# A decoder layer on one core: the adapter matrix in 64 columns with rows copied by transfers, and the softmax sums at another place

## The chip, the core and the metric

The kernel runs on one core of a Trainium2 chip: TensorE (PE in the rows; its weight loads PEld), VectorE (DVE), ScalarE (ACT), GpSimd (POOL) and SyncE (SP), which issues the transfers. The metric is device time in microseconds of one execution. Before the change the median of three runs is 644.62 us (642.24 to 644.95).

## The reference, cut to what matters

Three sublayers, each followed by a layer norm, over x of 32 × 64 rows of 512:

```python
x = _layernorm(x + _L0_attn_ref(x, w_gate, w_up, w_down))   # gated MLP, half of the values zeroed
x = _layernorm(x + _L0_xattn_ref(x, ctx_4096, ctx_4096))    # autocorrelation attention
x = _layernorm(x + _L0_ffn_ref(x, W, b, A, Bmat, LiMEs))    # linear layer with a mixed adapter

# inside _L0_xattn_ref: correlations of 64 delays, the 8 largest picked
w, idx = jax.lax.top_k(corr.transpose(0, 1, 3, 2), topk)
w = jax.nn.softmax(w, axis=-1)

# inside _L0_ffn_ref (RANK 32, 8 experts)
H = jnp.einsum('btd,od->bto', x, W) + b
z = jnp.einsum('btd,dr->btr', x, A)
delta_slice = jnp.einsum('bar,er->bae', z[:, anchors], LiMEs)
# logits from H and delta_slice, each over the largest magnitude of the whole batch
p_mix = jnp.einsum('bte,er->btr', weights_full, LiMEs)
delta = jnp.einsum('btr,ro->bto', z * p_mix, Bmat) * scaling
return H + delta
```

## The kernel before

The rows are cut into 16 tiles of 128. A first phase does the gated MLP tile by tile. A second phase, of which the change speaks, takes the tiles through the attention and the linear layer in a software pipeline: iteration m (m = 2 to 18, eight of them in a hardware loop of two rounds of four) holds work of four tiles. The order of each engine is written out by hand, and the engines meet through semaphores.

In a full iteration TensorE does, in order: `correlation` of tile m−1 (lines 752 and 753), `turn_weights` (a transpose, line 734), `spectra` of tile m, the rest of the linear layer of tile m−4 (`ffn_h_low`, line 792), `turn_x2` (transposes of the normalised rows of tile m−3, line 761), `weight_spectra` (three_rows, line 444), `ffn_h_high` (line 787), `ffn_z` (line 774: z of tile m−3, 8 matmuls), `long_spectra` of tile m+1 (line 444 again), `ffn_d` (line 801: z against the expert vectors) and `delayed_sum` (line 809). `long_spectra` is left out from m = 15 on, since no tile is left. In m = 17 z comes right behind `delayed_sum` and ahead of `ffn_h_high`; in m = 18 `last_z_and_first8` (lines 819 to 827) alternates z's matmuls with products that make only the first eight columns of the linear layer.

Matrix products are made of two halves in a reduced format, high and low, so that a product is high·high + high·low + low·high. The adapter matrix A has 32 columns. It is held in `was`, two tiles of 128 columns: in the first, columns 0 to 95 hold A's high part three times and columns 96 to 127 its low part (made by GpSimd, line 1778); in the second, columns 0 to 95 hold the high part and the rest is zero. One product with 128 columns so gives z in rows 0 to 31, again in 32 to 63 and 64 to 95, and the part from A's low half in 96 to 127. ScalarE copies it twice (`copy_z`): to `zt` for line 801, and to `z_all` for the tail. In the tail, z is multiplied by the mix of the experts (`mix_z`), and the four groups of 32 rows meet four groups of rows of `wbs`, the matrix that leads back to 512 columns: its high part, its low part (rows 32 to 63), and its high part twice more.

VectorE in a full iteration: the statistics of the second layer norm, `delay_peaks` (the 8 largest of each of 8 stretches of 64 correlations), `split_weights`, `delay_shifts` (peaks less the largest, then all correlations less the largest), `split_x2` (low half of the turned rows; waits for ScalarE's copy of them), two weight products (line 1219), `delay_picks` (the sum of the 8 exponentials, its reciprocal, then 8 picks) and the cross product (line 1210), for which the next iteration's `correlation` waits. ScalarE in the same iteration: the copy of the turned weights, the second norm (line 1568), the copies of the linear layer's result (`hraw`) and of the turned rows (`x2th`), the two exponentials, and the copies for the next tiles. SP issues the transfers one after another.

Of the kernel before, what the change touches and what calls it, by code (L numbers as in the profile page):

```python
# [37 lines left out]
P = 128  # L38
# [3 lines left out]
NT = 16  # L42
# [37 lines left out]
FFT_LOADS, SMALL_LOADS = 2, 9  # L80
# [21 lines left out]
def build(nc, x, xT, ctx_in, w_gateT, w_upT, w_downT, w_ffnT, b_ffn, a_ffn, b_mat, limes, limesT,  # L102
          dft, idft_c, idft_o, ident_in, expert_ids, block_mask, bit_f, bit_i, out):
    es = ExitStack()
    with es:
# [130 lines left out]
        ps_last_z = ps[:, 5, 0:P]  # L236
# [76 lines left out]
        z_kept = sem("z_kept")  # L313
        ds_done = sem("ds_done")
# [142 lines left out]
        def _(sp):  # L457
# [82 lines left out]
            sp.dma_start(lime_t[:], limesT).then_inc(small_in, 16)  # L540
# [10 lines left out]
            for m in range(NT - PLAIN + 1, NT):  # L551
                serve(m, m % PLAIN)
            for g in range(NT):
                if g == NT - 1:
                    sp.wait_ge(tout_last, 1)
                else:
                    sp.wait_ge(tout_ready, g + 1)
                sp.dma_start(out[g], tout[:, g % BATCH]).then_inc(stored[g % BATCH], 16)
# [5 lines left out]
        def _(pe):  # L564
# [158 lines left out]
            def iteration2(m, q, a, b, c, d, beside=None):  # L723
# [40 lines left out]
                def ffn_z():  # L764

                    if isinstance(m, int) and m == 3:
                        pe.wait_ge(ffn_hi, 3)
                        pe.wait_ge(ffn_lo, 2)
                        pe.wait_ge(preset, 7)
                    pe.wait_ge(x2t_hi, m - 2)  # L770
                    pe.wait_ge(x2t_lo, m - 2)
                    for k in range(KD):
                        for half in range(2):
                            mm = nc.tensor.matmul(ps_small[:, 0:P], lhsT=was[half][:, k], rhs=x2t[half][:, k],  # L774
                                                  start=(k == 0 and half == 0), stop=(k == KD - 1 and half == 1))
                    mm.then_inc(z_done, 1)
# [18 lines left out]
                def ffn_d():  # L795

                    if isinstance(m, int) and m == 3:
                        pe.wait_ge(small_in, 16 * SMALL_LOADS)
                    pe.wait_ge(z_copied, m - 2)
                    pe.wait_ge(z_kept, m - 2)  # L800
                    nc.tensor.matmul(ps_small[:, P:P + E], lhsT=zt[:], rhs=lime_t[:], start=True, stop=True).then_inc(ds_done, 1)
# [11 lines left out]
                def last_z_and_first8():  # L813
# [4 lines left out]
                    for k in range(KD):  # L818
                        nc.tensor.matmul(ps_last_z, lhsT=was[0][:, k], rhs=x2t[0][:, k], start=(k == 0), stop=False)
                        for half in range(2):  # L820
                            nc.tensor.matmul(ps_first8, lhsT=x2t[0][:, k], rhs=wfs[half][:, k, 0:E], start=(k == 0 and half == 0), stop=False)
                    pe.wait_ge(x2t_lo, NT)
                    for k in range(KD):
                        mm = nc.tensor.matmul(ps_last_z, lhsT=was[1][:, k], rhs=x2t[1][:, k], start=False, stop=(k == KD - 1))
# [122 lines left out]
        def _(dve):  # L947
# [232 lines left out]
            def iteration2(m, q, a, b, c, d):  # L1180
# [46 lines left out]

                def delay_shifts():
                    steps.settle()
                    wait(dve, wgt_ready, m - 1)  # L1230
                    steps.did(nc.vector.tensor_tensor(shift8[:], top8[:], peak.to_broadcast([P, TOPN, TOPN]), ALU.subtract))
                    steps.did(nc.vector.tensor_tensor(shifted[:], corr, peak.to_broadcast([P, TOPN, L]), ALU.subtract))

                def delay_picks():
# [3 lines left out]
                    steps.did(nc.vector.reciprocal(rden[:], den[:]))  # L1238
                    wait_apart(dve, exp_done, m * 2)
# [23 lines left out]
                if b:  # L1263
                    delay_peaks()
                if c and not (isinstance(m, int) and m == 2):
                    split_weights()
                if last_weights:
                    norm2_stats()
                if b:
                    delay_shifts()  # L1270
                if d and b:
# [12 lines left out]
                if isinstance(m, int) and m == NT:  # L1284

                    dve.wait_ge(wb_hi, 1)
                    nc.vector.tensor_tensor(wbs[R:2 * R], wb_raw[R:2 * R], wbs[R:2 * R].bitcast(F32), ALU.subtract).then_inc(wb_lo, 1)
# [95 lines left out]
            def mix_z(j):  # L1383

                dve.wait_ge(mix_done, j + 1)
                z = batch(z_all, j).rearrange("r g (a two) -> r (g a) two", two=2)
# [38 lines left out]
        def _(act):  # L1425
# [137 lines left out]
            def iteration2(m, q, a, b, c, d):  # L1563
# [11 lines left out]

                def exps():

                    begin = (m - 1) * DELAY_STEPS
                    act.wait_ge(delay_step, begin + TOPN + 1)
                    nc.scalar.activation(exp8[:], shift8[:], ACT.Exp).then_inc(exp_done, 1)  # L1580
                    act.wait_ge(delay_step, begin + TOPN + 2)
# [8 lines left out]
                def copy_z():  # L1590
                    act.wait_ge(z_done, m - 2)
                    wait(act, ds_done, m - 3)
                    z = ps_last_z if isinstance(m, int) and m == NT + 2 else ps_small[:, 0:P]
                    nc.scalar.copy(zt[:], z).then_inc(z_copied, 1)
                    nc.scalar.copy(row_of(z_all, m - 3), z).then_inc(z_kept, 1)
# [12 lines left out]
                if d:  # L1608
                    apply_norm2()
                    if not (isinstance(m, int) and m == 3):  # L1610
# [70 lines left out]
        def _(pool):  # L1681
# [61 lines left out]
            def iteration2(m, q, a, b, c, d):  # L1743
# [32 lines left out]
                if isinstance(m, int) and m == 2:  # L1776
                    pool.wait_ge(ffn_hi, 2)
                    low(was[0][:, :, 3 * R:], wa_raw[:], was[0][:, :, 0:R]).then_inc(ffn_lo, 1)
# [21 lines left out]
            nc.gpsimd.memset(was[1][:, :, 3 * R:].bitcast(F32), 0.0).then_inc(preset, 1)  # L1800
# [128 lines left out]
```

## Time and profile before

| | us |
|---|---|
| median of 3 runs | 644.62 (642.24 to 644.95) |
| the profiled execution | 646.12 |
| its span | 644.2 |
| TensorE busy | 612.1 (95%) |
| VectorE busy | 495.1 (77%) |
| ScalarE busy | 310.3 (48%) |
| GpSimd busy | 225.1 (35%) |

The span runs from the first to the last instruction; the execution's own time is 1.9 us longer. The second phase has the span from about 405 to 608 us, the tail what follows. A matmul's recorded duration holds its way through the array, so starts, not durations, tell how fast matmuls follow each other.

### The profile page before, as it was taken

How to read it: one execution, taken by the hardware profiler on the slowest of the kernel's cores; microseconds unless marked ns; L12 is line 12 of the kernel's file. 1: busy time of each engine (PE TensorE's matmuls, PEld its weight loads, DVE VectorE, ACT ScalarE, POOL GpSimd, SP SyncE). 2: the span in 40 equal slices, each digit the busy share in tenths (PEclk: the TensorE clock that was granted, in tenths of full speed). 3: DMA queues.
4: the chain of work that ended last, by engine and by line, in shares of the span. 5: the costliest groups of instructions: out<-in, count | busy, mean ns of one | idle time of the engine just before them, and what ended most of it. 6: DMA issues, size and time to landing. Idle time of an engine off the chain costs nothing.

```text
span 644.2 us, 10587 instructions
## 1 busy us (share of the span) xinstructions
PE 612.1 (95%) x3098; PEld 474.2 (74%) x3098; DVE 495.1 (77%) x1378; ACT 310.3 (48%) x521; POOL 225.1 (35%) x293
## 2 busy tenths in 40 slices
PE   8999899999999999999999988879999999998885
PEld 7777788888888888888888876746776667764552
DVE  5687787687687687687687678888888898887376
ACT  6755643553553553553553555344454554533226
POOL 1561111111111111111111104757677687754335
PEclk9999999999999999999999999989999999999878
DMA  8610001001001001001001025554434434230006
GB/s 358 209 47 2 17 17 34 17 18 34 16 16 33 16 16 33 16 16 33 16 16 33 1 60 159 153 158 115 115 100 128 118 98 125 71 99 0 1 1 261
DMA packets 23668, 44.71 MB, mean 69 GB/s; under 512 B 5233, under 2 KB 6129, under 8 KB 23633
## 3 DMA queue, kind: packets, MB, share of 16 engines
q1 hardware_dynamic: 23632, 44.30, 23.2%
q8 instruction: 15, 0.25, 0.2%
q14 instruction: 21, 0.16, 0.1%
HBM read 23.31 MB, written 4.19 MB: 43 GB/s over the span
## 4 chain that ended last, share of the span: by engine, by line
PE 76%; DVE 12%; ACT 4%; issue 3%; DMA 3%; POOL 1%; SPq 1%; DVEq 0%; POOLq 0%; ACTq 0%
PE ps L432 16%; PE ps L433 16%; PE ps L434 16%; PE ps L787 5%; PE ps L809 5%; PE ps L752 4%; PE ps L444 4%; PE ps L631 3%; PE ps L774 2%; ACT side L1479 2%; PE ps L792 2%; PE ps L761 2%; DMA x_all<-w_upT_dram 1%; DVE x_all L1102 1%; PE ps L734 1%
## 5 line engine op out<-in xcount | busy, mean ns | idle before, releaser
L1479 ACT ACTIVATE side<-mag,search 128x1376 int8<-128x1376 f32 x64 | 92.4, 1444 | 79.2 <-DVE search L968 41.1
L1689 POOL TENSOR_TENSOR stl<-x_all,sth 128x512 fp32r<-128x512 f32 x15 | 20.2, 1346 | 169.5 <-ACT sth L1444 152.9
L432 PE MATMUL ps<-wdh,sth 128*128 128x512 f32 (+1 forms) x176 | 72.2, 410 | 2.4 <-ACT sth L1472 1.3
L433 PE MATMUL ps<-wdl,sth 128*128 128x512 f32 (+1 forms) x176 | 69.7, 396 | 0.0
L434 PE MATMUL ps<-wdh,stl 128*128 128x512 f32 (+1 forms) x176 | 69.3, 394 | 0.0
L432 PE MATMUL ps<-wgh,sth 128*128 128x512 f32 (+1 forms) x180 | 68.2, 379 | 0.5 <-issue 0.5
L432 PE MATMUL ps<-wuh,xsh 128*128 128x512 f32 (+1 forms) x180 | 68.2, 379 | 0.0
L433 PE MATMUL ps<-wgl,sth 128*128 128x512 f32 (+1 forms) x180 | 67.0, 372 | 0.0
L434 PE MATMUL ps<-wuh,xsl 128*128 128x512 f32 (+1 forms) x180 | 66.8, 371 | 0.0
L434 PE MATMUL ps<-wgh,stl 128*128 128x512 f32 (+1 forms) x180 | 66.7, 371 | 0.0
L433 PE MATMUL ps<-wul,xsh 128*128 128x512 f32 (+1 forms) x180 | 66.6, 370 | 0.0
L1071 DVE TENSOR_TENSOR stl<-ps,sth 128x512 fp32r<-128x512 f32 (+1 forms) x48 | 28.7, 601 | 45.3 <-ACT sth L1472 29.9
L1469 ACT CAST sth<-ps 128x512 fp32r<-128x512 f32 (+1 forms) x48 | 24.5, 515 | 67.4 <-PE ps L631 67.3
L1689 POOL TENSOR_TENSOR xsl<-x_all,xsh 128x512 fp32r<-128x512 f32 x16 | 20.6, 1285 | 94.8 <-ACT xsh L1436 94.8
L752 PEld LDWEIGHTS ps<-ic,cross 128*128 128x128 f32 x256 | 30.6, 196 | 14.7 <-DVE cross L1210 8.0
L432 PEld LDWEIGHTS ps<-wdh,sth 128*128 128x128 f32 (+1 forms) x176 | 33.1, 188 | 9.6 <-issue 2.4
L434 PEld LDWEIGHTS ps<-wdh,stl 128*128 128x128 f32 (+1 forms) x176 | 33.1, 188 | 8.0
L432 PEld LDWEIGHTS ps<-wgh,sth 128*128 128x128 f32 x180 | 33.9, 188 | 5.8 <-issue 0.9
L432 PEld LDWEIGHTS ps<-wuh,xsh 128*128 128x128 f32 x180 | 33.8, 188 | 5.8
L433 PEld LDWEIGHTS ps<-wdl,sth 128*128 128x128 f32 (+1 forms) x176 | 33.2, 189 | 6.4
L434 PEld LDWEIGHTS ps<-wgh,stl 128*128 128x128 f32 x180 | 33.8, 188 | 5.5
L433 PEld LDWEIGHTS ps<-wul,xsh 128*128 128x128 f32 x180 | 34.0, 189 | 5.3
(231 smaller groups left out, 1510.0 us busy)
## 6 DMA issues: line engine op xcount, KB each, us to landing
vhat<-vhat SPq DMA_DIRECT2D x32, 256.0 KB, 3.7
x_all<-xT_dram SPq DMA_DIRECT2D x16, 256.0 KB, 2.6
x_all<-x_dram SPq DMA_DIRECT2D x16, 256.0 KB, 2.7
cx<-ctx_in_dram SPq DMA_DIRECT2D x16, 256.0 KB, 2.8
khat<-vhat SPq DMA_DIRECT2D x32, 128.0 KB, 2.0
khat<-vhat SPq DMA_DIRECT2D x64, 64.0 KB, 2.0
out_dram<-tout SPq DMA_DIRECT2D x16, 256.0 KB, 2.2
x_all<-w_gateT_dram SPq DMA_DIRECT2D x4, 688.0 KB, 6.0
```

What stands on the lines that cost most here:

```text
L432: nc.tensor.matmul(out_ap, lhsT=a[0], rhs=b[0], start=start, stop=False)
L433: nc.tensor.matmul(out_ap, lhsT=a[0], rhs=b[1], start=False, stop=False)
L434: return nc.tensor.matmul(out_ap, lhsT=a[1], rhs=b[0], start=False, stop=stop)
L444: mm = nc.tensor.matmul(banks[row], lhsT=a[u][half], rhs=b[v][half], start=k == 0, stop=k == 2)
L631: mm = nc.tensor.transpose(st_bank(n - 1, r)[0:rows(k), j * P:(j + 1) * P], cand[:, k * P:k * P + rows(k)], ident[:])
L752: mm = nc.tensor.matmul(ps_corr[:, j * P:(j + 1) * P], lhsT=cross[:, 1 - p, h, j * P:(j + 1) * P], rhs=ic[:, h], start=(h == 0), stop=(h = ...
L787: nc.tensor.matmul(ps_h, lhsT=x2t[0][:, k], rhs=wfs[half][:, k], start=(k == 0 and half == 0), stop=False)
L809: mm = nc.tensor.matmul(ps_sum[row * L:(row + 1) * L], lhsT=io[:, 2 * row + h], rhs=spec[:, row, h], start=(h == 0), stop=(h == 1))
L1071: last = nc.vector.tensor_tensor(flat[1], st_bank(t, r)[:, 0:(full - k0) * P], flat[0].bitcast(F32), ALU.subtract)
L1469: last = nc.scalar.copy(st[0][:, k0:full].rearrange("p k t -> p (k t)"), st_bank(t, r)[:, 0:(full - k0) * P])
L1479: nc.scalar.activation(side[:], mag[:, p], ACT.Sign, bias=thr[:], scale=-1.0, accum_out=balance[:]).then_inc(balanced, 1)
L1689: return nc.gpsimd.tensor_tensor(out_ap, raw, hi.bitcast(F32), ALU.subtract)
```

## The change

`was` is used with 64 columns: A's high part in 0 to 31, its low part in 32 to 63 (zero in the second tile). z comes out in 64 rows. `lime_t` is loaded into 64 rows by two transfers, and line 801's product runs over 64 rows. The tail's groups of rows 64 to 95 and 96 to 127 are copied from rows 0 to 31 by transfers that SP issues, two when z of twelve tiles is kept and two when all sixteen are; `mix_z` waits for them. The low part of `wbs` moves to rows 96 to 127 to match. Apart from that, VectorE's `delay_shifts` and `delay_picks` are cut into four pieces that stand in another order, and ScalarE's first exponential moves ahead of two copies.

```diff
-FFT_LOADS, SMALL_LOADS = 2, 9
+FFT_LOADS, SMALL_LOADS = 2, 10
...
-            sp.dma_start(lime_t[:], limesT).then_inc(small_in, 16)
+            sp.dma_start(lime_t[0:R], limesT[0:R]).then_inc(small_in, 16)
+            sp.dma_start(lime_t[R:2 * R], limesT[P - R:P]).then_inc(small_in, 16)
...
+            for k, tiles in enumerate((slice(0, NT - BATCH), slice(NT - BATCH, NT))):
+                sp.wait_ge(z_kept, tiles.stop)
+                for r in (2, 3):
+                    sp.dma_start(z_all[r * R:(r + 1) * R, tiles], z_all[0:R, tiles]).then_inc(z_spread[k], 16)
...
-                            mm = nc.tensor.matmul(ps_small[:, 0:P], lhsT=was[half][:, k], rhs=x2t[half][:, k],
+                            mm = nc.tensor.matmul(ps_small[0:2 * R, 0:P], lhsT=was[half][:, k, 0:2 * R], rhs=x2t[half][:, k],
...
-                    nc.tensor.matmul(ps_small[:, P:P + E], lhsT=zt[:], rhs=lime_t[:], start=True, stop=True).then_inc(ds_done, 1)
+                    nc.tensor.matmul(ps_small[:, P:P + E], lhsT=zt[0:2 * R], rhs=lime_t[0:2 * R], start=True, stop=True).then_inc(ds_done, 1)
...
-                        nc.tensor.matmul(ps_last_z, lhsT=was[0][:, k], rhs=x2t[0][:, k], start=(k == 0), stop=False)
+                        nc.tensor.matmul(ps_last_z, lhsT=was[0][:, k, 0:2 * R], rhs=x2t[0][:, k], start=(k == 0), stop=False)
...
+                def shift_peaks():
+
+                    steps.settle()
+                    steps.did(nc.vector.tensor_tensor(shift8[:], top8[:], peak.to_broadcast([P, TOPN, TOPN]), ALU.subtract))
+
                 def delay_shifts():
-                    steps.settle()
+
                     wait(dve, wgt_ready, m - 1)
-                    steps.did(nc.vector.tensor_tensor(shift8[:], top8[:], peak.to_broadcast([P, TOPN, TOPN]), ALU.subtract))
...
-                def delay_picks():
+                def delay_sums():
...
                 if b:
                     delay_peaks()
+                    shift_peaks()
...
                 if b:
                     delay_shifts()
+                    delay_sums()
                 if d and b:
                     split_x2()
...
+                if j == 0:
+                    dve.wait_ge(z_spread[0], 2 * 16)
+                if j == NT // BATCH - 1:
+                    dve.wait_ge(z_spread[1], 2 * 16)
...
-                    nc.scalar.copy(zt[:], z).then_inc(z_copied, 1)
-                    nc.scalar.copy(row_of(z_all, m - 3), z).then_inc(z_kept, 1)
+                    nc.scalar.copy(zt[0:2 * R], z).then_inc(z_copied, 1)
+                    nc.scalar.copy(row_of(z_all[0:2 * R], m - 3), z).then_inc(z_kept, 1)
...
                 if d:
                     apply_norm2()
+                if b:
+                    peak_exps()
+                if d:
                     if not (isinstance(m, int) and m == 3):
                         copy_h()
                     copy_x2t()
...
-                        nc.scalar.copy(w[:, :, 0:3 * R].rearrange("p k (c r) -> p k c r", c=3),
-                                       wa_raw[:].unsqueeze(2).to_broadcast([P, KD, 3, R])).then_inc(ffn_hi, 1)
+                        nc.scalar.copy(w[:, :, 0:R], wa_raw[:]).then_inc(ffn_hi, 1)
```

On VectorE, one iteration of the loop, from the peaks (`top`) to the weight products (`spec`). `shift` and `shifted` are the peaks and the correlations less the largest, `wtsl` the split of the turned weights, `x2tl` that of the turned rows, `den` and `rden` the sum of exponentials and its reciprocal. Before:

```order
L1226 MAX top<-ps 128x8 x8
L1203 TENSOR_TENSOR wtsl<-ps,wtsh 128x512
L376 ISA
L1231 TENSOR_TENSOR shift<-top 128x64
L1232 TENSOR_TENSOR shifted<-ps,top 128x512
L1251 TENSOR_TENSOR x2tl<-ps,x2th 128x512
L1216 ISA
L1217 REGISTER_ALU
L1219 TENSOR_TENSOR spec<-vhat,ps 128x1024
L1216 REGISTER_ALU
L1219 TENSOR_TENSOR spec<-vhat,ps 128x1024
L1235 REGISTER_ALU
```

Two rows further stand `den` (line 1236) and `rden` (line 1238), and then the picks. The same place now:

```order
L1234 MAX top<-ps 128x8 x8
L377 ISA
L1239 TENSOR_TENSOR shift<-top 128x64
L1211 TENSOR_TENSOR wtsl<-ps,wtsh 128x512
L1244 TENSOR_TENSOR shifted<-ps,top 128x512
L1248 ISA
L1249 TENSOR_REDUCE den<-exp 128x8
L377 REGISTER_ALU
L1251 RECIPROCAL rden<-den 128x8
L1267 TENSOR_TENSOR x2tl<-ps,x2th 128x512
L1224 REGISTER_ALU
L1225 REGISTER_ALU
```

`shift` moved ahead of `wtsl`, and `den` and `rden` moved from behind the weight products to ahead of `x2tl`.

On ScalarE, the same iteration of the loop, from the copy of the turned weights (`wtsh`) to the second exponential (`shifted`); `exp` is the first exponential, of the peaks. Before:

```order
L1574 CAST wtsh<-ps 128x512
L1567 ISA
L1568 ACTIVATE x<-x,moves,rstd 128x512
L1598 REGISTER_ALU
L345 REGISTER_ALU
L1600 COPY hraw<-ps 128x512
L1588 CAST x2th<-ps 128x512
L1579 ISA
L1580 ACTIVATE exp<-shift 128x64
L1581 REGISTER_ALU
L1582 ACTIVATE shifted<-shifted 128x512
```

And now:

```order
L1596 CAST wtsh<-ps 128x512
L1589 ISA
L1590 ACTIVATE x<-x,moves,rstd 128x512
L1600 ISA
L1601 ACTIVATE exp<-shift 128x64
L1622 REGISTER_ALU
L346 REGISTER_ALU
L1624 COPY hraw<-ps 128x512
L1612 CAST x2th<-ps 128x512
L1605 REGISTER_ALU
L1606 ACTIVATE shifted<-shifted 128x512
```

The first exponential moved ahead of the copies `hraw` and `x2th`.

## Rows read from the trace of the kernel before

**Rows 1.** The page's first part: busy us, share of the span, instructions.
```profile
PE 612.1 (95%) x3098; PEld 474.2 (74%) x3098; DVE 495.1 (77%) x1378; ACT 310.3 (48%) x521; POOL 225.1 (35%) x293
```

**Rows 2.** The chain of waits, one tile: start us, us, what.
```profile
505.27 0.84 PE ps L774 x8
...
507.01 0.32 PE ps L801 x2
...
516.83 0.84 PE ps L774 x8
```

**Rows 3.** Timeline of matmuls, one z: start us, us, engine, line, out<-in, xcount [idle<-releaser].
```profile
504.88 0.40 PE L787 MATMUL ps<-wfsl,x2th 128*128 128x512 f32 x1
505.11 0.22 PE L774 MATMUL ps<-x2th,wash 128*128 128x128 f32 x1
...
506.61 0.40 PE L444 MATMUL ps<-csh,dftsl 64*128 64x512 f32 x2
506.94 0.39 PE L801 MATMUL ps<-lime_t,zt 128*128 128x8 f32 x2
```

**Rows 4.** Timeline of weight loads, the same stretch.
```profile
505.11 0.19 PEld L774 LDWEIGHTS ps<-x2tl,wasl 128*128 128x128 f32 x1
...
505.78 0.19 PEld L774 LDWEIGHTS ps<-x2tl,wasl 128*128 128x128 f32 x1
506.04 0.19 PEld L444 LDWEIGHTS ps<-csh,dftsh 64*128 64x128 f32 x2
...
507.25 0.20 PEld L809 LDWEIGHTS ps<-spec,io 128*64 128x64 f32 x4
...
509.12 0.30 PEld L752 LDWEIGHTS ps<-ic,cross 128*128 128x128 f32 x2 [0.81 <-issue]
```

**Rows 5.** Weight loads by line and shape: busy us, mean ns | idle before.
```profile
L774 PEld LDWEIGHTS ps<-x2tl,wasl 128*128 128x128 f32 x60 | 11.5, 191 | 0.7
...
L809 PEld LDWEIGHTS ps<-spec,io 128*64 128x64 f32 x128 | 8.1, 141 | 15.1 <-issue 11.2 <-DVE spec L1219 3.6
...
L585 PEld LDWEIGHTS ps<-presets,search 128*1 128x1 f32 x32 | 1.4, 81 | 5.8 <-issue 5.8
```

**Rows 6.** Timeline of VectorE, from the sums to the next split of rows.
```profile
505.84 0.21 DVE L1236 TENSOR_REDUCE den<-exp 128x8 f32<-128x64 f32 x1
...
506.22 0.09 DVE L1242 MATCH_VALUE_LOAD picked<-exp,shifted 128x8 f32 x1
...
507.77 1.21 DVE L1210 TENSOR_TENSOR cross<-khat,ps 128x1024 f32<-128x1024 f32 x1
...
514.53 0.69 DVE L1251 TENSOR_TENSOR x2tl<-ps,x2th 128x512 fp32r<-128x512 f32 x1 [0.76 <-ACT x2th L1588]
```

**Rows 7.** Timeline of ScalarE, from the norm to the first exponential.
```profile
513.33 0.59 ACT L1600 COPY hraw<-ps 128x512 f32<-128x512 f32 x1 [0.17 <-PE ps L792]
513.91 0.59 ACT L1588 CAST x2th<-ps 128x512 fp32r<-128x512 f32 x1
514.39 0.26 ACT L1580 ACTIVATE exp<-shift 128x64 f32<-128x64 f32 x1
```

**Rows 8.** Timeline of matmuls, line 801 in tile 12.
```profile
575.93 0.36 PE L801 MATMUL ps<-lime_t,zt 128*128 128x8 f32 x2 [0.61 <-ACT z_all L1595]
```

**Rows 9.** Timeline of weight loads, the last tile's z.
```profile
605.43 0.19 PEld L819 LDWEIGHTS ps<-x2th,wash 128*128 128x128 f32 x1 [0.91 <-ACT x2th L1588]
...
606.76 0.53 PEld L824 LDWEIGHTS ps<-x2tl,wasl 128*128 128x128 f32 x4
```

**Rows 10.** The tile z_all: duration ns min/median/max, first and last start us.
```profile
L1595 ACT COPY z_all<-ps x16: 272/272/274, 436.3 to 607.6; 128x128 f32<-128x128 f32 x8, 128x128 f32 x8
L1388 DVE TENSOR_TENSOR z_all<-z_all,ps x4: 680/688/689, 621.1 to 624.6; 128x512 f32<-128x512 f32 x4
```

**Rows 11.** The page's transfers: issues, KB each, us to landing.
```profile
vhat<-vhat SPq DMA_DIRECT2D x32, 256.0 KB, 3.7
```

**Rows 12.** Timeline of SP, the load of lime_t.
```profile
415.13 0.72 SPq L540 DMA_DIRECT2D lime_t<-limesT_dram  x1
```

More of the change, by code:

```diff
@@ L235, in build @@
         ps_first8 = ps[:, 6, 0:E]
-        ps_last_z = ps[:, 5, 0:P]
+        ps_last_z = ps[0:2 * R, 5, 0:P]
         const_in, exact_in, dft_in, fft_in, ffn_in, small_in, preset = (
@@ L313, in build @@
         z_kept = sem("z_kept")
+        z_spread = [sem("z_spread0"), sem("z_spread1")]
         ds_done = sem("ds_done")
@@ L823, in last_z_and_first8 @@
                     for k in range(KD):
-                        mm = nc.tensor.matmul(ps_last_z, lhsT=was[1][:, k], rhs=x2t[1][:, k], start=False, stop=(k == KD - 1))
+                        mm = nc.tensor.matmul(ps_last_z, lhsT=was[1][:, k, 0:2 * R], rhs=x2t[1][:, k], start=False, stop=(k == KD - 1))
                     mm.then_inc(z_done, 1)
@@ L1238, in delay_picks @@
                     steps.did(nc.vector.reciprocal(rden[:], den[:]))
+                def delay_picks():
                     wait_apart(dve, exp_done, m * 2)
@@ L1286, in iteration2 @@
                     dve.wait_ge(wb_hi, 1)
-                    nc.vector.tensor_tensor(wbs[R:2 * R], wb_raw[R:2 * R], wbs[R:2 * R].bitcast(F32), ALU.subtract).then_inc(wb_lo, 1)
+                    nc.vector.tensor_tensor(wbs[3 * R:], wb_raw[3 * R:], wbs[3 * R:].bitcast(F32), ALU.subtract).then_inc(wb_lo, 1)
                 if d and not c:
@@ L1574, in copy_wt, with peak_exps @@
                     nc.scalar.copy(wts[0][:], ps_wt).then_inc(wt_hi, 1)
+                def peak_exps():
+                    act.wait_ge(delay_step, (m - 1) * DELAY_STEPS + TOPN + 1)
+                    nc.scalar.activation(exp8[:], shift8[:], ACT.Exp).then_inc(exp_done, 1)
                 def exps():
[L1578 to L1581, printed above, removed]
+                    act.wait_ge(delay_step, (m - 1) * DELAY_STEPS + TOPN + 2)
                     nc.scalar.activation(shifted[:], shifted[:], ACT.Exp).then_inc(exp_done, 1)
@@ L1592, in copy_z @@
                     wait(act, ds_done, m - 3)
-                    z = ps_last_z if isinstance(m, int) and m == NT + 2 else ps_small[:, 0:P]
-                    nc.scalar.copy(zt[:], z).then_inc(z_copied, 1)
-                    nc.scalar.copy(row_of(z_all, m - 3), z).then_inc(z_kept, 1)
+                    z = ps_last_z if isinstance(m, int) and m == NT + 2 else ps_small[0:2 * R, 0:P]
+                    nc.scalar.copy(zt[0:2 * R], z).then_inc(z_copied, 1)
+                    nc.scalar.copy(row_of(z_all[0:2 * R], m - 3), z).then_inc(z_kept, 1)
                 def copy_h():
@@ L1777, in iteration2 @@
                     pool.wait_ge(ffn_hi, 2)
-                    low(was[0][:, :, 3 * R:], wa_raw[:], was[0][:, :, 0:R]).then_inc(ffn_lo, 1)
+                    low(was[0][:, :, R:2 * R], wa_raw[:], was[0][:, :, 0:R]).then_inc(ffn_lo, 1)
             nc.gpsimd.memset(neg_half[:], -0.5).then_inc(preset, 1)
@@ L1799, in _ @@
             pool.wait_ge(down_done, NT)
-            nc.gpsimd.memset(was[1][:, :, 3 * R:].bitcast(F32), 0.0).then_inc(preset, 1)
+            nc.gpsimd.memset(was[1][:, :, R:2 * R].bitcast(F32), 0.0).then_inc(preset, 1)
             nc.gpsimd.memset(minus_one[:], -1.0).then_inc(preset, 1)
```

## The prediction

> **What bounds the kernel now.** I read the page first. TensorE is busy 95% of the span and VectorE 77% [rows 1]; busy shares alone say little here, so I went to the chain of waits through the second phase, where the sixteen tiles pass one after another. From one z product to the next it is made of TensorE pieces alone, and a tile takes 516.83 − 505.27 = 11.56 us [rows 2]. The z product stands in that chain with 0.84 us, the product with the expert vectors (line 801) with 0.32 us [rows 2]. So in these tiles a shorter TensorE stretch shortens the tile, if no other engine is just behind. Then I read the timelines of matmuls and of weight loads through one z product, to see what sets its 0.84 us, and the timelines of VectorE and ScalarE beside it, to see who is next.
>
> What the reader is to see: a 512-column matmul of line 787 starts at 504.88 and its successor at 505.11, 0.23 us for 512 columns, so 128 columns stream in about 0.06 us [rows 3]. The z matmuls have 128 columns each but their loads stand further apart: from 505.11 to 505.78 in six steps, 0.112 us each [rows 4]. The load sets the pace. A load of 128 columns is recorded with 191 ns, one of a single column with 81, so 110 ns belong to the columns, the very step just found; the one load of 64 columns in the program, line 809, has 141 ns, 60 above the single column [rows 5].
>
> A second thing: a change in the shape of the part of the array that is used empties the engine. The last z load starts at 505.78, so its matmul streams from 505.89 to 505.95; the next matmuls use 64 rows (line 444), and their load starts at 506.04, 0.09 us later, not ahead of time [rows 4]. The same after line 444: last pair at 506.61, plus 0.23 is 506.84, and line 801 with 128 rows starts at 506.94 [rows 3]. Within one shape, loads go ahead under the running matmul. So a change of shape costs 0.09 us and a load that nothing hides.
>
> **VectorE is just behind.** Its cross product ends at 507.77 + 1.21 = 508.98 and the correlation that waits for it loads at 509.12 [rows 4, 6]; TensorE's own work is there at the same time (the delayed sum of line 809 ends in these tenths of a microsecond). Taking time from TensorE alone would thus make VectorE the bound almost at once. Before the cross product stand the sum and the reciprocal: from 505.84 to the first pick's load at 506.22, 0.38 us [rows 6]. That is what the second half of the change moves.
>
> **The change, part by part.**
>
> *z with 64 columns.* Before, from the first z load to the load behind it: 506.04 − 505.11 = 0.93 us [rows 4]. After: the matmuls of line 787 use 128 columns and z uses 64, a new change of shape: 0.09 empty, 0.06 for the first load, then eight streams at the larger of load and stream, both 0.06, and 0.09 at the change to line 444, which was there already. 0.09 + 0.06 + 0.48 + 0.09 = 0.72 us, 0.21 less. The 0.06 is not shown in a run of short narrow matmuls; bounds: 0.06 (loads hidden) and 0.12 (load and stream after each other). I take 0.06, because line 809 has four narrow loads within 0.20 us while its first 512-column matmuls have just begun [rows 4].
>
> *Line 801 with 64 rows.* It now has the shape of line 444 ahead of it: no empty 0.09 and no open load of 0.11, so 0.20 less. It needs the two copies of z by ScalarE, which come 0.21 earlier with z itself. TensorE gains 0.41 us a tile, in the twelve tiles in which line 444 stands between z and line 801.
>
> *Sums moved on VectorE.* They stand now behind the shifted values and ahead of the split of the turned rows, where VectorE waits 0.76 us for ScalarE [rows 6]. 0.41 us of work fits; were the cover gone, the split and the weight products would come later and the gain of 0.38 with them. The small subtraction moves ahead of the split of the weights; that split comes a little later, and TensorE needs it only after turning x2. So the cross product ends 0.38 earlier. The tile is shortened by the smaller of 0.41 (TensorE) and 0.38 plus what slack VectorE had: I take 0.39. Twelve tiles: 4.7 us.
>
> *The small exponential ahead of two copies on ScalarE.* ScalarE sits idle 0.17 us ahead of the hraw copy and copies the turned rows right behind it [rows 7]. The exponential of 64 columns fills that gap (it is ready by then: its subtraction follows the peaks directly). Cost 0; without the cover up to its own 0.26 us a tile [rows 7].
>
> *Tiles 12 and 13* have no line 444 behind z; TensorE waits there for the copies of z (0.61 us ahead of line 801) [rows 8]. They gain z's 0.21 each, less 0.09 for a new change of shape behind line 801 in the second: 0.3 together. In tile 14 z follows line 809, of its own new shape, and gains 0.36, but line 801 stands between lines 787 and 792 and costs two changes of shape, 0.37: zero.
>
> *The last tile costs.* There z alternates with eight-column products that use 128 columns: twelve loads from 605.43 to 606.76 [rows 9], 0.333 us for each group of one z and two others. After, each group changes shape twice: 0.06 + 0.06 + 0.09, then 0.11 + 0.11 + 0.09, is 0.52. Four groups: +0.75; the four low z matmuls behind give back 0.20. +0.55, all on the path, since the tail begins with this z.
>
> *The rest.* The rows copied by transfers: the last z is kept at 607.6 and first used by VectorE at 621.1 [rows 10], 13 us for transfers of 64 KB, where 256 KB between the same memories took 3.7 [rows 11]; hidden, with two more waits on VectorE, about 0.05. The load of lime_t becomes two: one more issue on SP, up to the 0.72 of the old one [rows 12]; queued behind it are the bias, the adapter's loads and tile 2's gather for the cross product, which VectorE reaches later in any case; I take 0.1, bounds 0 and 0.7. The copies of the adapter shrink off the path.
>
> Sum: −4.7 − 0.3 + 0.55 + 0.05 + 0.1 = −4.3 us. The profiled execution took 646.12 us, so 641.8 in its terms; the median of the runs shown is 644.62, 1.5 below, and the same difference gives **640.3 us**. About 0.5% (3.2 us) is what a measurement of this kernel can tell from no change.
>
> **Rivals.**
>
> A. Narrow loads aren't hidden under the matmul before: 0.12 a step. z then takes 8 × 0.12 + 0.18 = 1.14, 0.21 more, line 801 gives 0.20 back: +0.1 over twelve tiles, +0.5 in tiles 12 and 13, +0.8 at the end, +0.1: 646.1. For it: no run of short narrow matmuls is in the trace. Against: the four loads of line 809. The Trainium skill (TensorE: Matmul & The Clock Gate, The mechanism) states that "LDWEIGHTS overlaps with in-flight MATMULs only when row_grp differs", which is this rival. For the full array the trace disagrees: same rows, yet 0.112 us a step where 0.11 and 0.06 after each other would be 0.17. Chance 0.20.
>
> B. The sums don't leave VectorE's path (the exponential is late, the wait before the split is filled): VectorE binds, and about 0.07 a tile is left: −0.8 − 0.3 + 0.7, 644.2. Against: 0.76 idle for 0.41 of work. Chance 0.08.
>
> C. Slower: each narrow matmul empties the engine before the next load, as at a change of shape: 0.21 a step, z 8 × 0.21 + 0.09 = 1.77, +0.84; with 0.20 back +0.64 in twelve tiles, +1.8 in tiles 12 and 13, +1.1 at the end: 655.3. It decides from 0.27 us more a tile. Against it stand again line 809's loads. Chance 0.07; 0.02 more for slower by something else.
>
> **How the numbers follow.** The forecast has 0.60, and 0.03 are left for half-way steps. Its own range is 638.0 (0.41 in every tile, no cost at the start, and the lowest of the runs shown lies 2.4 below their median) to 642.5. The range of 8 in 10 reaches over B to A: 638.0 to 646.2. Faster by over 0.5%: 0.61; within: 0.30 (A, B, the weak end of the forecast); slower: 0.09.
>
> **What would show it.** z's matmuls about 0.06 us apart, and line 444's load 0.2 earlier behind line 787; line 801 right behind line 444's last pair; cross products ending 0.38 earlier and the split of turned rows with about 0.35 us of idle time before it; a tile of 11.2 us; the group of the last tile 0.5 us instead of 0.33. Steps of 0.11 or more between z's matmuls would make the prediction wrong, as would tiles still of 11.5 us with VectorE's cross product ahead of the correlation.

## The result and the profile after

The changed kernel takes 638.6 us (median of 14 runs, 634.46 to 642.22), the kernel before, beside it, 643.83 (14 runs). The ratio is 0.9895, with a 95% interval of 0.9876 to 0.9915; of the 644.62 us of the earlier runs that is 637.9, so 6.8 us less. Run once more beside other kernels, it came to 0.9884 (0.9848 to 0.9920). The forecast was 640.3 us, 4.3 less: the direction was right, and the gain is about half as large again.

A caution on the profiled execution, 634.46 us with a span of 632.6, the fastest of its 14: where TensorE's granted clock was low differs between executions. The fifteenth interval between two tiles (from its addition to the last one) took 9.00 us before, at a mean granted clock of 0.81, and 7.37 here, at 1.00; in the second profiled execution of the changed kernel it took 9.01, again at 0.81. So whole spans aren't compared below, but stretches at the full 2.4 GHz. From 440 to 560 us, where tiles 1 to 11 lie, the granted clock is 1.00 in both traces.

The measure of a tile is the distance between two additions ahead of the second norm on VectorE (line 1192 before, 1200 after), one for each tile. (Line numbers are higher in the changed kernel: 801 is 809 there, 809 is 817, 444 is 445, 774 is 782.) Over the eleven intervals from the second addition to the thirteenth it fell from 11.61 to 11.11 us (11.10 in the second execution).

The chain of waits, for the stretch that answers to [rows 2] (start us, us, what):

```profile
488.76 2.34 DVE spec L1227 x2
...
492.67 1.14 DVE cross L1218
...
493.94 2.05 PE ps L760 x16
...
501.73 0.48 PE ps L782 x8
...
503.13 0.12 PE ps L809 x2
```

Before, the tile of [rows 2] was TensorE alone. Now VectorE's weight products (`spec`), picks and cross product stand in some tiles, TensorE's pieces in others: the two take turns. Where TensorE's pieces stand, z has 0.48 us in place of 0.84 and the product with the expert vectors 0.12 in place of 0.32.

The timeline of matmuls through one z, as [rows 3] (128\*64 in a row: 128 rows, 64 columns of the array):

```profile
501.33 0.40 PE L795 MATMUL ps<-wfsl,x2th 128*128 128x512 f32 x1
501.57 0.22 PE L782 MATMUL ps<-x2th,wash 128*64 128x128 f32 x1
...
501.99 0.22 PE L782 MATMUL ps<-x2tl,wasl 128*64 128x128 f32 x1
```

And that of weight loads, as [rows 4]:

```profile
501.33 0.14 PEld L782 LDWEIGHTS ps<-x2th,wash 128*64 128x64 f32 x1
...
502.14 0.19 PEld L445 LDWEIGHTS ps<-csh,dftsh 64*128 64x128 f32 x2
...
502.49 0.21 PEld L445 LDWEIGHTS ps<-csh,dftsl 64*128 64x128 f32 x2
502.78 0.38 PEld L809 LDWEIGHTS ps<-lime_t,zt 64*128 64x128 f32 x2
503.18 0.20 PEld L817 LDWEIGHTS ps<-spec,io 128*64 128x64 f32 x4
...
505.21 0.30 PEld L760 LDWEIGHTS ps<-ic,cross 128*128 128x128 f32 x2 [0.97 <-issue]
```

Three things are to be seen. z's matmuls follow each other in (501.99 − 501.57) / 7 = 0.06 us. The first narrow load (501.33) is made while a 128-column matmul streams, and the first z matmul starts 0.24 behind that one, as one of the same shape would: going from 128 to 64 columns leaves no hole. Going from 128 rows to 64 does: the last z has streamed by 501.99 + 0.06 = 502.05, and line 445 starts at 502.14. So z, from its first matmul to the load behind it, takes 502.14 − 501.57 = 0.57 us where it took 0.93.

VectorE, as [rows 6], and ScalarE, as [rows 7], one tile:

```profile
503.87 1.22 DVE L1218 TENSOR_TENSOR cross<-khat,ps 128x1024 f32<-128x1024 f32 x1
...
509.83 0.21 DVE L1249 TENSOR_REDUCE den<-exp 128x8 f32<-128x64 f32 x1
...
510.55 0.69 DVE L1267 TENSOR_TENSOR x2tl<-ps,x2th 128x512 fp32r<-128x512 f32 x1 [0.27 <-ACT x2th L1612]
```

```profile
509.01 0.24 ACT L1601 ACTIVATE exp<-shift 128x64 f32<-128x64 f32 x1
509.44 0.59 ACT L1624 COPY hraw<-ps 128x512 f32<-128x512 f32 x1 [0.19 <-PE ps L800]
```

The sums stand in the gap ahead of the split of the turned rows, of which 0.27 us are left, and the exponential is over before the copy `hraw` could begin. The cross product ends at 503.87 + 1.22 = 505.09, and the correlation that waits for it loads at 505.21. TensorE's waits from 440 to 560 us now name it (us in total, times, longest):

```profile
PE ps L760 <- DVE cross L1218: 0.8, 4, 0.3
```

This list leaves out waits under 0.15 us. With them, the correlation waits for the cross product in each of the eleven tiles from 449 to 560 us, 0.01 to 0.31 us, 0.13 on average.

### The profile page after: what moved, and what is told of

It reads as the page before. It is cut to its first block, busy times and chain, and to the rows that moved or that the text cites. A ratio compares the mean times of both kernels' runs of the same rounds, so it can differ in the third digit from the quotient of the medians.

```text
span 632.6 us, 10579 instructions
## 1 busy us (share of the span) xinstructions
PE 600.3 (95%) x3098; PEld 466.5 (74%) x3098; DVE 495.1 (78%) x1378; ACT 308.5 (49%) x521; POOL 225.4 (36%) x293
## 4 chain that ended last, share of the span: by engine, by line
PE 70%; DVE 18%; ACT 4%; issue 4%; DMA 2%; POOL 1%; SPq 1%; DVEq 0%; POOLq 0%; ACTq 0%
PE ps L433 17%; PE ps L434 16%; PE ps L435 16%; PE ps L760 4%; DVE spec L1227 3%; PE ps L639 3%; PE ps L795 2%; PE ps L445 2%; DVE picked L1258 2%; PE ps L817 2%; DVE cross L1218 2%; PE ps L800 2%; ACT side L1501 2%; PE ps L729 1%; PE ps L769 1%
```

## The experiments

Tiles are the mean of the same eleven intervals. "Ratio" is to the kernel before, run beside on the same chip.

| kernel | ratio (95% interval) | tile, us |
|---|---|---|
| before | 1 | 11.61 |
| changed | 0.9895 (0.9876 to 0.9915) | 11.11 |
| z and line 801 alone | 0.9954 (0.9926 to 0.9982) | 11.42 |
| sums and exponential alone | 1.0000 (0.9971 to 1.0029) | 11.61 |
| changed, z's loads 128 columns wide | 0.9969 (0.9942 to 0.9995) | 11.40 |
| changed, expert product over 128 rows | 0.9918 (0.9893 to 0.9944) | 11.25 |
| changed, other order on TensorE | 1.0373 (1.0320 to 1.0426) | 13.59 |
| changed, one comparison for the picks | 0.9930 (0.9903 to 0.9957) | 11.24 |
| both of these | 1.0358 (1.0305 to 1.0411) | 13.59 |
| changed, comparison in VectorE's gap | 0.9915 (0.9882 to 0.9948) | 11.04 |

**The halves apart.** First the changed kernel with VectorE's and ScalarE's old order:

```diff
 # VectorE and ScalarE of the changed kernel
-                    shift_peaks()      # ahead of the split of the weights
+                    shift_peaks()      # ahead of delay_shifts
...
-                    delay_sums()       # ahead of split_x2
+                    delay_sums()       # behind the weight products, ahead of the picks
...
-                    peak_exps()        # ahead of copy_h and copy_x2t
+                    peak_exps()        # behind them, ahead of the second exponential
```

> The z half of the change alone: 64 columns, 64 rows in line 809, transfers at the end; VectorE and ScalarE in their old order. Tile = time from one second-norm add on VectorE to the next, mean over the eleven tiles 1 to 11: 11.61 us before, 11.11 us with the whole change. Theory: the z half shortens TensorE by 0.53 us a tile, but VectorE's cross product was at most 0.14 us behind it, so it becomes the bound: a tile of 11.45 to 11.55 us, and 1.5 to 2.5 us less than before in all, since the last tiles gain too. Rival (VectorE was not close, all comes from TensorE): a tile of 11.1 us, 6 us less than before.

Then the kernel before with the new order alone (the same lines the other way round):

> The other half alone: the kernel before, with the sums and the small exponential at their new places. Theory: TensorE sets the tile before, so cross products end 0.38 us earlier and wait for nothing: a tile of 11.55 to 11.61 us, 0 to 0.7 us less in all. Rival (VectorE set the tile): a tile of 11.2 us, 4 to 5 us less.

Measured: 11.42 us a tile for z alone, a little below what was expected, and 11.61, no change, for the order alone. In the first, TensorE's waits become (440 to 560 us):

```profile
PE ps L760 <- DVE cross L1218: 5.2, 10, 0.6
```

So with TensorE lighter and VectorE's old order, VectorE sets 11.42; before, TensorE set 11.61 and VectorE had 0.19 in hand. "VectorE" stands here for the path that ends with its cross product. Its first 4.6 us, from the correlation to the transposes of the normalised rows, are TensorE's work; z, the high half of the linear layer and the delayed sum lie outside it. In the second, VectorE's waits, first of the kernel before and then of this one, show the gap ahead of the split half filled, and the wait at the addition grown by as much:

```profile
DVE x2tl L1251 <- ACT x2th L1588: 8.2, 10, 1.1
DVE x L1192 <- PE ps L809: 3.7, 10, 0.6
```

```profile
DVE x L1192 <- PE ps L809: 7.4, 10, 0.9
DVE x2tl L1259 <- ACT x2th L1600: 4.0, 10, 0.6
```

The work moved as planned, and TensorE took the gain: alone, 0 us and 0.19; together, 0.50.

**What a narrow load and a change of rows are worth.**

```diff
-   ps_small[0:2 * R, 0:P], lhsT=was[half][:, k, 0:2 * R]
+   ps_small[:, 0:P], lhsT=was[half][:, k]                 # columns from 64 on are zero
```

> The whole change, but z's loads take 128 columns again (columns 64 to 127 hold zeros, the rows that come of them are not used); line 809 keeps its 64 rows. Theory (a change in the number of columns costs nothing; the z stretch fell from 0.93 to 0.57 us by shorter loads alone): 0.36 us back on TensorE, less what VectorE hides of it: z matmuls 0.11 apart, a tile of 11.35 to 11.47 us, 3.5 to 4.8 us above the whole change. Rival (a change of columns costs 0.15 us as I predicted): wide loads save that, 0.21 back, a tile of 11.2 to 11.3 us.

Measured: 11.40 us. The loads of this kernel, the second of z and the one behind z:

```profile
505.98 0.19 PEld L782 LDWEIGHTS ps<-x2tl,wasl 128*128 128x128 f32 x1
...
506.91 0.19 PEld L445 LDWEIGHTS ps<-csh,dftsh 64*128 64x128 f32 x2
```

z's first matmul starts with this second load, so z takes 0.93 us again, 0.36 more than with narrow loads.

```diff
-   lhsT=zt[0:2 * R], rhs=lime_t[0:2 * R]
+   lhsT=zt[:], rhs=lime_t[:]              # rows from 64 on are zeroed once
```

> The changed kernel, but the product with the expert vectors runs over 128 rows again (rows 64 to 127 of both operands are zero), so that a change of rows stands ahead of it and none behind it. Theory (a change of rows costs 0.09 us and an unhidden load of 0.11): 0.17 to 0.20 us more on TensorE in each full tile, of which VectorE's margin hides 0.08 to 0.2; the tile goes from 11.11 to between 11.11 and 11.23 us, 0 to 1.5 us on the whole, and the product's load starts 0.2 us behind the last pair of the three-row product. Rival (the gain of that product came from the earlier copies of z alone): the tile stays at 11.11 and the product's load follows the pair without a gap.

Measured: 11.25 us, a little above what was expected. Its weight loads:

```profile
507.24 0.19 PEld L445 LDWEIGHTS ps<-csh,dftsl 64*128 64x128 f32 x2
507.80 0.30 PEld L809 LDWEIGHTS ps<-lime_t,zt 128*128 128x128 f32 x2 [0.37 <-issue]
508.12 0.20 PEld L817 LDWEIGHTS ps<-spec,io 128*64 128x64 f32 x4
```

The hole ahead of the product is back: 0.88 us from the first to the last of these rows, 0.69 (502.49 to 503.18) in the changed kernel, 0.19 more.

**The shapes by themselves.** In the changed kernel, five idle matmuls ahead of the second phase were replaced by groups of three 384-column matmuls: over 128 rows and 128 columns, 128 and 64, 128 and 128, 64 and 128, 128 and 128, in the reduced format; then the full format.

```diff
-            keep_warm(ps_corr, ident[:], ident[:], 5)
+            shapes(dfts[0], (all_, all_), (all_, low_), (all_, all_), (low_, all_), (all_, all_))
+            shapes(dft_raw, (all_, low_), (all_, high_), (all_, all_))
```

> The disputed cost by itself: in place of the five matmuls that keep TensorE busy ahead of the second phase, groups of three matmuls of 384 columns, in this order of used rows x columns: 128x128, 128x64 (the lower columns), 128x128, 64x128, 128x128 in the reduced format, then in full format 128x64 (lower), 128x64 (upper columns), 128x128. Within a group starts should stand 0.16 to 0.18 us apart. Theory (rows matter, columns from the first on do not): the same step at the two changes between 128x128 and 128x64, and 0.2 us more (0.09 empty and an open load of 0.11) at both changes to and from 64 rows. Rival (any change of shape costs it): 0.15 to 0.2 us more at all of them.

The weight loads of the reduced format (one execution; neighbours without idle time between them stand in one row, under the shape of the first):

```profile
399.74 1.51 PEld L903 LDWEIGHTS ps<-dftsh 128*128 128x128 f32 x9 [0.36 <-issue]
401.50 0.47 PEld L903 LDWEIGHTS ps<-dftsh 64*128 64x128 f32 x3 [0.25 <-issue]
402.21 0.47 PEld L903 LDWEIGHTS ps<-dftsh 128*128 128x128 f32 x3 [0.25 <-issue]
402.93 0.19 PEld L903 LDWEIGHTS ps<-dft_raw 128*64 128x64 f32 x2 [0.24 <-issue]
```

The first row holds nine loads: 128, 64 and again 128 columns, with no hole at either change. At both changes of rows there are 0.25 us without a load. In the reduced format, and from the first column on, a change of columns is free and one of rows is not. The last row is the change to the full format with 64 columns: there is a hole too, but the format changes with the columns, and which of the two makes it stays open.

**Which engine is next, and by how much.** Two edits each make one engine lighter. The first (its guards and the return to 128 rows aren't shown) puts the three-row product of the next tile right behind that of the weights and the expert product, over 128 rows, last, to save two changes of rows:

```diff
                 if c:
                     weight_spectra()
+                long_spectra(m + 1, 1 - p)
                 if d:
                     ffn_h_high()
                     ffn_z()
-                long_spectra(m + 1, 1 - p)
-                if d:
-                    ffn_d()
                 delayed_sum()
+                if d:
+                    ffn_d()
```

> The changed kernel with another order on TensorE: the three-row product of the next tile stands right behind that of the weights, z and the high half of the linear layer behind both, then the delayed sum, and last the product with the expert vectors, over 128 rows. Two changes of rows instead of four in a tile, so about 0.4 us less on TensorE. Theory (VectorE's cross product now sets the tile and TensorE is 0.1 us behind it): the tile stays at 11.03 to 11.11 us, within 1 us on the whole, and TensorE waits longer for the cross product. Rival (TensorE still sets the tile): 10.7 to 10.8 us a tile, 4 us less on the whole.

Measured: 13.59 us, which neither theory had. The edit brought a wait of its own: in its new place `long_spectra` waits for the first weight product of the same iteration.

```profile
492.91 0.50 PE L445 MATMUL ps<-csh,dftsh 64*128 64x512 f32 x2 [1.69 <-DVE spec L1227]
```

With such a wait in every tile the granted clock falls as well. Tiles at the full clock take 12.7 to 13.0 us, 1.6 or more above the changed kernel, and the others, with a stretch at 1.2 GHz that begins with the end of the wait, 14.1 to 14.4. The busy time from 440 to 560 us (PE, PEld, DVE, ACT, POOL, then the mean granted clock, 1.00 in the changed kernel; DMA share and GB/s) is:

```profile
440.00:560.00 120.00, 105.86 (x617) 72.80 (x615) 88.38 (x343) 50.29 (x116) 72.90 (x97) 0.93 0.36 99
```

So this order says nothing of which engine is next. The second edit replaces VectorE's eight picks by one comparison:

```diff
-   for g in range(TOPN): match_replace(out=picked[:, g], in_to_replace=exp8[:, g], in_values=shifted[:, g], ...)
+   tensor_tensor(picked[:], shifted[:], exp8[:, :, TOPN - 1:TOPN].to_broadcast([P, TOPN, L]), ALU.is_ge)
...
-   gpsimd.tensor_tensor(flat[0], flat[1], flat[0], ALU.subtract)
+   gpsimd.tensor_tensor(flat[0], flat[1], flat[0], ALU.mult)
```

> The changed kernel with VectorE's eight picks (1.55 us) replaced by one comparison of all exponentials with the eighth largest of their stretch (about 0.65 us); GpSimd then multiplies where it subtracted. VectorE has about 0.9 us less in a tile. Theory (TensorE is 0.08 to 0.2 us behind VectorE): the tile goes from 11.11 to 10.9 to 11.03 us, 1 to 2.5 us less on the whole, and the correlation then follows the delayed sum, not the cross product. Rival (VectorE alone sets the tile): 10.2 to 10.4 us, 8 to 11 us less.

Measured: 11.24 us, 0.13 more than the changed kernel, which neither theory had. The comparison over the whole run (duration ns, smallest, median, largest), and one of them beside GpSimd's work:

```profile
L1256 DVE TENSOR_TENSOR picked<-shifted,exp x16: 684/1317/1783, 414.7 to 583.7; 128x512 f32<-128x512 f32 x16
```

```profile
496.61 1.33 DVE L1256 TENSOR_TENSOR picked<-shifted,exp 128x512 f32<-128x512 f32 x1
```

```profile
496.11 1.27 POOL L1713 TENSOR_TENSOR x1sl<-x_all,x1sh 128x512 fp32r<-128x512 f32 x1
497.35 1.73 POOL L1713 TENSOR_TENSOR csl<-cx,csh 128x512 fp32r<-128x512 f32 x1
```

With both operands in SBUF it takes 0.68 us at best and 1.32 in the median. The one shown begins at 496.61 and lasts until GpSimd's operation is over (497.35 in its rows) and 0.59 us more; GpSimd's next, 1.29 us in the changed kernel, takes 1.73. GpSimd is late with the weights in consequence (TensorE's waits, 440 to 560 us):

```profile
PE ps L742 <- POOL wgt L1798: 1.6, 7, 0.3
```

The Trainium skill (SBUF — State Buffer, SBUF: two separate sides) says that a VectorE operation with two SBUF inputs and a GpSimd operation that reads SBUF take turns, whichever starts first holding the pair of ports until it ends. The rows agree, in both directions.

Both edits together:

> Both edits: the one comparison on VectorE and TensorE's order with two changes of rows. Theory (two loops, each just behind the other): neither alone brings much, both together 10.6 to 10.75 us a tile, 4 to 6 us less than the changed kernel, with GpSimd's weights or the turn of weights that waits for them as the next bound (GpSimd has 0.4 us of idle time ahead of that turn now). Rival (the gains add up): the sum of the two kernels' single gains.

Measured: 13.59 us, the wait of the order again; what was expected of the two edits together stays untested.

The last edit lets the comparison read the correlations in PSUM, puts it behind the sums, into the gap ahead of `split_x2`, and drops the picks (GpSimd's multiplication, and a wait each on GpSimd and TensorE that go with it, aren't shown):

```diff
                     steps.did(nc.vector.reciprocal(rden[:], den[:]))
+                    steps.did(nc.vector.tensor_tensor(picked[:], corr, top8[:, :, TOPN - 1:TOPN].to_broadcast([P, TOPN, L]), ALU.is_ge))
...
-                    delay_picks()
```

> The changed kernel with the eight picks replaced by one comparison that reads the correlations where TensorE left them and stands in VectorE's idle time ahead of the split of the turned rows; GpSimd multiplies where it subtracted and waits for the second exponential itself. With an operand in PSUM the comparison should take the 0.68 us of the other 128x512 operations with one (the comparison with both operands in SBUF took 1.32 beside a busy GpSimd), 0.2 us of it behind the idle time: VectorE's cross product then ends about 1.3 us earlier. Theory (TensorE is 0.08 to 0.2 us behind VectorE, GpSimd further): the tile goes from 11.11 to 10.92 to 11.03 us, 1 to 2.2 us less on the whole than the changed kernel, the correlation follows the delayed sum and TensorE waits for nothing in a full tile. Rival (GpSimd or the norm's chain is as near as TensorE): the tile stays at 11.05 or more, with a wait for GpSimd's weights or the norm ahead of a TensorE step.

> The changed kernel itself, for the comparison with the run above on one chip: 0.987 to 0.992 of the kernel before, tiles of 11.08 to 11.14 us.

Measured: 11.04 us a tile against 11.10 of the changed kernel beside it; the ratios, 0.9915 and 0.9884, can't be told apart. The comparison, then VectorE's waits from 440 to 560 us, then the end of a tile on VectorE and TensorE:

```profile
L1252 DVE TENSOR_TENSOR picked<-ps,top x16: 639/640/641, 411.5 to 576.7; 128x512 f32<-128x512 f32 x16
...
DVE x L1200 <- PE ps L817: 16.4, 10, 1.8
```

```profile
503.22 1.22 DVE L1218 TENSOR_TENSOR cross<-khat,ps 128x1024 f32<-128x1024 f32 x1
```

```profile
504.09 1.94 PE L817 MATMUL ps<-spec,io 128*64 128x512 f32 x8
505.96 0.49 PE L760 MATMUL ps<-ic,cross 128*128 128x128 f32 x2
```

The cross product ends at 504.44, 1.5 us ahead of the correlation, which now follows the delayed sum; VectorE waits for TensorE, 1.64 us in every tile. So 11.04 us is what the path through TensorE needs for a tile after the change. VectorE's path needs 11.10 beside it, and perhaps less beside a still lighter TensorE: the edit that was to show this brought its own wait, so 11.10 is an upper bound. The two are at most 0.06 apart, less than the expectation's 0.08 to 0.2, and that is all that a cross product 1.4 us earlier brings.

The measured 11.04 lies between theory (11.03 at most, TensorE waiting for nothing) and rival (11.05 or more), and the wait for the norm that the rival named is there. In this kernel the transposes of the normalised rows (`turn_x2`) start 0.42 us on average behind the last matmul of the low half, and matmuls without a hole follow each other in 0.24. So about 0.18 of the 11.04 us is TensorE waiting for the norm, which begins with the addition behind the delayed sum.

The bounds add up. From 11.04 for TensorE's path, wide z loads make 11.04 + 0.36 = 11.40 (measured 11.40), the expert product over 128 rows 11.04 + 0.19 = 11.23 (11.25), and both 11.59 (before: 11.61).

## Why the prediction was right in direction and short in size

**The step that failed: a change in the shape of the used part of the array empties the engine.** It was read from two places, line 444 behind z and line 801 behind line 444, and both are changes of rows. It was then used for columns as well. That put 0.09 and a load of 0.06 ahead of z that aren't there: z takes 0.57 us and not 0.72, its gain is 0.36 and not 0.21. The same step charged the last tile with 0.75, for changes of columns alone. (Its charges of 0.09 in tile 13 and 0.37 in tile 14 were for changes of rows behind and around line 801, and did come: 0.06 and 0.28.) The Trainium skill (TensorEngine Tiling (Array Packing), Key Properties) says that changing the tiling mode drains TensorE, and its list of configurations has 128×64 apart from 128×128. For rows the traces agree (0.09 us and a load in the open, 0.25 without a load in the trial of shapes); for 64 columns from the first on they don't, and the measurement decides.

**Term by term.**

- *The tile, 0.39 us forecast, 0.50 measured.* The forecast took the smaller of two gains. Both were larger. TensorE's limit fell from 11.61 to 11.04, 0.57 and not 0.41: 0.36 from z, 0.19 from line 801 (0.20 forecast). VectorE's limit fell from 11.42 to 11.10 or less, 0.32 at least (0.38 forecast), and it had 0.19 in hand, of which the forecast counted 0.01. The smaller gain is VectorE's, 0.51; since 11.10 was read off the changed kernel itself, this end of the sum has no second measurement. That the tile ends with VectorE's cross product was named as a sign against the forecast at 11.5 us; it came at 11.1, since both limits fell.
- *Twelve tiles, −4.7 forecast.* 12 × 0.50 = −6.0. (The first interval is taken at the mean of the eleven; its own clock differs between traces.)
- *Tiles 12 and 13, −0.3.* 11.26 to 10.90 and 12.90 to 12.60: −0.66. It is z's 0.36 in each, less 0.06 for the change of rows behind line 801 in the second.
- *Tile 14, 0.* About as forecast, for another reason. From the start of its z to the low half behind it TensorE needs 2.98 us before and 2.86 after (z gains 0.41, line 801's two changes of rows cost 0.28), and then its transposes wait for the norm of the last tile (their loads stand idle 0.37 us before, 0.44 after), so what is shorter ahead of them hardly counts. From the last addition to the first z matmul of the last tile (the first rows below) it is 5.31 us before and 5.26 after.
- *The last tile, +0.55.* It gained. In the second execution of the changed kernel the matmuls of its first product and of the low half behind z:

```profile
601.89 0.28 PE L827 MATMUL ps<-x2th,wash 128*64 128x128 f32 x1 [0.67 <-ACT x2th L1612]
...
603.31 0.56 PE L835 MATMUL ps<-wfsh,x2tl 128*128 128x8 f32 x4
```

and the same two of the kernel before:

```profile
605.43 0.33 PE L819 MATMUL ps<-x2th,wash 128*128 128x128 f32 x1 [0.68 <-ACT x2th L1588]
...
607.27 0.56 PE L827 MATMUL ps<-wfsh,x2tl 128*128 128x8 f32 x4
```

  1.42 us against 1.84: −0.42, the same as from the last addition to the end (44.13 to 43.71). The twelve loads change seven times between 64 and 128 columns, and no change leaves a hole, as [rows 9] are to be compared with:

```profile
601.89 0.13 PEld L827 LDWEIGHTS ps<-x2th,wash 128*64 128x64 f32 x1 [0.91 <-ACT x2th L1612]
601.94 0.19 PEld L829 LDWEIGHTS ps<-wfsh,x2th 128*128 128x128 f32 x1
...
602.16 0.14 PEld L827 LDWEIGHTS ps<-x2th,wash 128*64 128x64 f32 x1
```

- *The transfers and SP's queue, +0.15.* Nothing of it is to be seen. As [rows 10], the transfers that copy z's rows and the mix that needs them:

```profile
L560 SPq DMA_DIRECT2D z_all<-z_all x4: 508/598/1005, 569.8 to 599.1; - x4
L1410 DVE TENSOR_TENSOR z_all<-z_all,ps x4: 681/684/689, 610.1 to 612.8; 128x512 f32<-128x512 f32 x4
```

  The last is issued at 599.1, eleven us ahead of the first use.

The sum is −6.0 − 0.66 − 0.42 = −7.1 us against −4.3 forecast, and −6.8 by the ratio (its interval: −5.5 to −8.0). Of the 2.8 between them 1.3 lie in the twelve tiles, 1.0 in the last, 0.4 in tiles 12 and 13, and 0.15 in the transfers and SP's queue. In the last tile and, but for 0.03, in tiles 12 and 13 it is the charge for columns. The twelve tiles needed both errors: with z's true gain and the old reading of VectorE it would still be 0.39 a tile, with VectorE's true slack and the old z 0.41.

**The second step that failed: how far VectorE was behind.** It was read at one place, the 0.14 us between the cross product and the load that waits for it, and taken as nearly no slack. Its limit by experiment was 0.19 below TensorE's. At that place the reading was nearly right: the load comes 0.15 us behind the cross product on average, and still 0.11 with z alone changed, where it does wait for it, so 0.04 us were in hand there. The rest stood at another wait, which the traces show. Before, the addition on VectorE waits for the delayed sum (3.7 us in ten tiles, in the row above); the norm begins with that addition, and the transposes wait for the norm. One tile before (the last matmul of the low half and the transposes behind it):

```profile
512.83 0.39 PE L792 MATMUL ps<-wfsh,x2tl 128*128 128x512 f32 x1
513.22 0.44 PE L761 MATMUL ps<-ident,x 128*128 128x128 f32 x2
```

and one with z alone changed:

```profile
511.84 0.39 PE L800 MATMUL ps<-wfsh,x2tl 128*128 128x512 f32 x1
512.08 0.33 PE L769 MATMUL ps<-ident,x 128*128 128x128 f32 x1
```

The transposes start 0.39 us behind the low half's last matmul before and 0.24 with z alone; the means over the tiles are 0.41 and 0.26. With TensorE lighter the delayed sum ends earlier, the addition waits no more, the norm is early, and ScalarE's copy, the split and VectorE's products follow. That is the other 0.15 of the 0.19 us.

**The steps that held.** The load sets the pace of short matmuls, and half the columns halve it, 0.112 to 0.060. The row that this was forecast from did not show it, and that it came out so was in part luck: line 809 loads its 64 columns in 141 ns, but line 734 loads 128 in the same time.

```profile
L734 PEld LDWEIGHTS ps<-ident,wgt 128*128 128x128 f32 x64 | 7.5, 141 | 0.9 <-POOL wgt L1774 0.9
```

A change of rows costs 0.09 and an open load (line 801, 0.19 by experiment). The sums and the exponential cost nothing where they stand: with the order alone the cross products end 0.50 us ahead of the correlation on average, where it was 0.15 (0.38 earlier was forecast). The transfers are hidden. VectorE was just behind, and neither half does alone what both do.

**The rivals.** A, narrow loads not hidden: no; seven steps of 0.060 us, where the load of about 0.06 and the stream of 0.06 behind each other would be 0.12. The Trainium skill's sentence on it (TensorE: Matmul & The Clock Gate, The mechanism), that loads overlap with matmuls only where the rows differ, isn't borne out: these are the same 128 rows. B, VectorE's path unchanged: no, at least 0.32 us shorter. C, a drain at each narrow matmul: no. The range's low end, 638.0, rested on 0.41 a tile, the size of TensorE's gain that was itself too small by the columns; 0.50 a tile and a gain at the end lie just below it.

## What to carry to other kernels

A rule read at two places is only as wide as those places: both changes of shape were changes of rows, so ask which property changed before its cost is charged to another. Where two engines are nearly level, give each its own limit for the tile and take one away at a time: the limits here were 11.61 and 11.42 before, 11.04 and at most 11.10 after, and the tile's gain was the distance between the larger ones. What an engine has in hand can stand at another wait than the last of its tile: here it stood ahead of the transposes. Before an order is rewritten, list each moved step's waits and ask what they wait for in its new place; the reordering that saved two changes of rows lost 2.5 us a tile to one of them and to the lower clock that came with it.

## What the runs showed of the hardware that was not expected

- In the reduced format a weight load of fewer columns, from the first on, joins the stream at no cost, both ways, in runs of three (the trial of shapes) and alternating (the last tile).
- A comparison of 128x512 took 0.64 us with an operand in PSUM in each of its 16 times, though a GpSimd operation ran beside 14 of them. With both operands in SBUF it took 0.68 and 0.69 in the two cases that began while GpSimd was idle, and 0.79 to 1.78 in the 14 that began beside a GpSimd operation.
- With a wait of 1.6 to 1.8 us in each tile the granted clock fell to 1.2 GHz in four stretches between 440 and 560 us, 0.93 in the mean, where it holds 1.00 without that wait.
